# The last four convolution bursts are parted, with a set of W1 products between their halves

### What is the reference?

```python
# x: (8, 64, 256, 256) f32, HID = 256, P = 4
x = x + conv(group_norm(x, G=32))

def conv(x):
    h = gelu(einsum('bchw,oc->bohw', x, w1) + b1)        # 64 -> 256 channels
    y = einsum('bchw,oc->bohw', h, w2) + b2              # 256 -> 64 channels
    y = y.reshape(b, c, H // P, P, W // P, P).transpose(0, 2, 4, 3, 5, 1)
    yf = rfft2(y, axes=(3, 4), norm='ortho')             # in patches of 4 x 4
    yf = yf * (cweight[..., 0] + 1j * cweight[..., 1])
    y = irfft2(yf, s=(P, P), axes=(3, 4), norm='ortho')
    return y.transpose(0, 5, 1, 3, 2, 4).reshape(b, c, H, W)
```

### What was edited?

Each of the four bursts of 256 columns is issued in two calls. The first four of channels (`m == 0`, with the burst's waits) stands where the burst stood; the third set of W1 of the couple follows, then the second four (`m == 1`), whose last product gives `z_ready`, then the fourth set of W1. The eight bursts of 512 columns have one four only, and their order is as it was. The products, their operands and what they write are the same.

```diff
@@ -427,26 +427,27 @@
                 if s == SETS - 1:
                     last.then_inc(mm2_done, 1)
 
-            def convolve_burst(k, j):
+            def convolve_burst(k, j, m):
 
                 first, chunks, cl, fours = BURSTS[k]
                 n = chunks * BLK
-
-                pe.wait_ge(transposed, first + chunks)
-                pe.wait_ge(ycopied, TWO * (j + 1))
-                if k:
-
-                    pe.wait_ge(z_added, NI * k)
-                for m in range(fours):
-                    for q in range(QUARTERS):
-                        l = cl + m * QUARTERS + q
-                        for row in range(QUARTERS):
-                            i, ch = divmod(row, CH)
-                            rows = slice(row * SQ, (row + 1) * SQ)
-                            last = T.matmul(z_of(NI * k + i)[q * SQ:(q + 1) * SQ, ch, m * n:(m + 1) * n],
-                                            wconv[rows, l, ch * SQ:(ch + 1) * SQ],
-                                            channel(first, chunks, l, rows), start=True, stop=True)
-                last.then_inc(z_ready, 1)
+                if m == 0:
+
+                    pe.wait_ge(transposed, first + chunks)
+                    pe.wait_ge(ycopied, TWO * (j + 1))
+                    if k:
+
+                        pe.wait_ge(z_added, NI * k)
+                for q in range(QUARTERS):
+                    l = cl + m * QUARTERS + q
+                    for row in range(QUARTERS):
+                        i, ch = divmod(row, CH)
+                        rows = slice(row * SQ, (row + 1) * SQ)
+                        last = T.matmul(z_of(NI * k + i)[q * SQ:(q + 1) * SQ, ch, m * n:(m + 1) * n],
+                                        wconv[rows, l, ch * SQ:(ch + 1) * SQ],
+                                        channel(first, chunks, l, rows), start=True, stop=True)
+                if m == fours - 1:
+                    last.then_inc(z_ready, 1)
 
             def convolve(n):
 
@@ -501,10 +502,14 @@
             for j in BURST_PAIRS:
 
                 first = SETS * j + 6
+                k = BURST_PAIRS.index(j)
                 mm1(first)
                 mm1(first + 1)
-                convolve_burst(BURST_PAIRS.index(j), j)
+                convolve_burst(k, j, 0)
                 mm1(first + 2)
+                if BURSTS[k][3] > 1:
+
+                    convolve_burst(k, j, 1)
                 mm1(first + 3)
                 for v in range(SETS * (j + 1), SETS * (j + 2)):
                     mm2(v)
```

### What does the profiler show before the change?

The page is one execution under the profiler, slowest core; times in us unless marked ns, Lnnn a source line. Parts: engine busy times, 40 slices in busy tenths (PEclk is TensorE's granted clock), DMA queues, the critical chain, the costliest instruction groups (busy, mean ns, idle before and its releaser), DMA issues.

```text
span 315.2 us, 6559 instructions; the slowest of 8 cores (313.3 to 315.2 us)
## 1 busy us (share of the span) xinstructions
PE 265.8 (84%) x2932; PEld 108.6 (34%) x2932; DVE 165.5 (53%) x249; ACT 174.6 (55%) x167; POOL 2.2 (1%) x6
## 2 busy tenths in 40 slices
PE   0200078999999999999999999999999999999971
PEld 0000077733333333333333333333333333344461
DVE  0687989903443333444333366666666655563353
ACT  1200000088787778877778866666666666556610
POOL 0100000100000000000000000000000000000000
PEclk9999999999999999999999999999999999999978
DMA  7999999700000000000000046788778787774686
GB/s 185 309 342 341 341 348 312 266 2 0 2 0 2 0 2 3 0 2 0 2 0 2 2 141 181 252 255 262 272 259 257 257 275 243 241 255 135 203 265 269
DMA packets 12124, 51.11 MB, mean 162 GB/s; under 512 B 1344, under 2 KB 1344, under 8 KB 10176
## 3 DMA queue, kind: packets, MB, share of 16 engines
q1 hardware_dynamic: 11952, 50.34, 49.0%
q10 hardware_dynamic: 144, 0.36, 0.4%
HBM read 33.91 MB, written 16.78 MB: 161 GB/s over the span
## 4 chain that ended last, share of the span: by engine, by line
PE 79%; DMA 13%; DVE 4%; issue 1%; DVEq 1%; SPq 0%; ACT 0%
PE hps L409 35%; PE yps L425 26%; DMA image<-x 13%; PE zps L425 9%; PE yps L446 4%; PE hps L477 2%; DVE stats L359 2%; PE hps L466 1%; PE zps L446 1%; PE zps L466 1%; DVE image L338 1%; DVE image L346 0%; SPq L196 0%; DVEq L303 0%; DVE early L304 0%
## 5 line engine op out<-in xcount | busy, mean ns | idle before, releaser
L246 ACT ACTIVATE hid<-hps,small 128x1024 f32<-128x1024 f32 x127 | 138.8, 1114 | 86.5 <-PE hps L409 86.4
L409 PE MATMUL hps<-image,w1scaled 64*64 64x512 f32 x1016 | 128.0, 592 | 0.0
L338 DVE STREAM_TRANSPOSE image<-ysb 128x512 f32<-128x512 f32 x64 | 64.1, 1049 | 117.8 <-ACT ysb L256 115.3
L425 PE MATMUL yps<-hid,small 64*64 64x512 f32 x768 | 92.8, 589 | 0.0
L409 PEld LDWEIGHTS hps<-image,w1scaled 64*64 64x64 f32 x1016 | 37.4, 133 | 69.8 <-issue 65.1
L425 PEld LDWEIGHTS yps<-hid,small 64*64 64x64 f32 x768 | 29.6, 133 | 52.8 <-issue 51.3
L359 DVE BATCH_NORM_STATS2 stats<-image 128x6 f32<-128x512 f32 x64 | 39.2, 679 | 14.6 <-DMA image<-x 14.6
L477 PE MATMUL hps<-wconv 128*128 128x128 f32 x114 | 18.6, 325 | 29.2 <-DVE stats L359 29.2
L256 ACT ACTIVATE ysb<-yps,small 128x1024 f32<-128x1024 f32 x23 | 25.6, 1111 | 26.7 <-issue 26.7
L425 PE MATMUL zps<-hid,small 64*64 64x512 f32 x256 | 33.2, 589 | 0.0
L477 PEld LDWEIGHTS hps<-wconv 128*128 128x128 f32 x114 | 16.8, 222 | 32.3 <-issue 29.6
(11 more groups left out here) (39 smaller groups left out, 41.7 us busy)
## 6 DMA issues: line engine op xcount, KB each, us to landing
image<-x SPq DMA_DIRECT2D x15, 1024.0 KB, 12.3
sums<-xo SPq DMA_DIRECT2D x24, 512.0 KB, 5.7
out<-sums SPq DMA_DIRECT2D x24, 512.0 KB, 5.9
image<-xo SPq DMA_DIRECT2D x8, 512.0 KB, 6.9
out<-image SPq DMA_DIRECT2D x7, 512.0 KB, 4.2
image<-x SPq DMA_DIRECT2D x1, 512.0 KB, 11.1
image<-x SPq DMA_DIRECT2D x2, 256.0 KB, 7.8
out<-image SPq DMA_DIRECT2D x2, 256.0 KB, 3.8
```

The lines of the kernel that those rows point to most:

```text
L246: nc.scalar.activation(hid[:, u % KEPT], h_of(u), ACT.Gelu, bias=b1[:, u % SETS:u % SETS + 1]).then_inc(gelu_done, 1)
L338: V.transpose(turned(TWO * j + a), ysb[:, j % 2, a]).then_inc(transposed, 1)
L409: last = T.matmul(h[there, i], w1scaled[own, s * C:(s + 1) * C], image[own, TWO * j + a], start=True, stop=True)
L425: last = T.matmul(y[own, h], w2[there, s], hid[there, u % KEPT, i], start=s == 0, stop=s == SETS - 1)
```

### How long did it take before?

| what | value |
| --- | --- |
| median of three runs | 318.34 us (318.22 to 318.91) |
| the profiled execution | 316.93 us, span 315.2 us |
| spans of the eight cores | 313.3 to 315.2 us |
| TensorE busy in products | 265.8 us (84%) |
| ScalarE busy | 174.6 us (55%) |
| VectorE busy | 165.5 us (53%) |
| chain that ended last, by engine | TensorE 79%, DMA 13%, VectorE 4% |
| products of the bursts (L446) | 256 into zps, 15.1 us; 256 into yps, 14.9 us |
| adds of the bursts (L346) | 12 from yps, 1225 ns each; 12 from zps, 1214 ns each |

### Faster or slower?

The edit cost 1.1% of the run time.

| kernel | median | runs | ratio |
| --- | --- | --- | --- |
| before | 318.61 us (318.22 to 318.91) | 4 | 1 |
| with the change | 322.31 us (322.00 to 322.69) | 4 | 1.0114 (1.0101 to 1.0128) |

The changed kernel is 3.6 us slower (318.61 x 0.0114), within 3.2 to 4.1 us; the two medians differ by 3.70 us.

The account below looks back on a forecast made before the run. The prediction took TensorE to bound the kernel where the change acts; W2 starting 0.77 us later in each of four bursts gave 3.1 us, so 321.4 us, range 320.5 to 322.1, slower by over 0.2% at 93%.

Parts of the forecast that it names:

- TensorE bounds this stretch and the wait of W2 on the add has hardly any room: Last four bursts: the chain is TensorE work alone; add ends 249.33, W2 starts 249.76, two sets of W1 between.
- Nothing behind takes it back: After the four bursts: the 3.1 us lost stays lost, as TensorE carries the chain nearly to the end.
- 0.77 us for each burst: First set of W2 behind each parted burst: starts at 250.53 against 249.76, 0.77 us later, 3.1 us over four bursts.
- the first half to the first product of W1: Parted burst: first half starts at 246.57, W1 at 247.23, 0.07 us before the half's last pass ends at 247.30.
- one set of W1 between two bursts of small products: Between the halves: one set takes 0.89 us and entering a burst 0.11, so the second half starts at 248.23.
- the last product's modelled end to the start of the add: Behind the second half: its products end at 248.96 and VectorE's add starts at 249.00.
- the end of the add to W2: Behind VectorE's add out of yps: the add ends at 250.23 and W2 starts some 0.3 us later, at 250.53.
- the second half: Second four of channels, behind one set of W1: runs from 248.23 to 248.96.
- About 0.7 us of it is idle TensorE: Before the first set of W2: of the 0.77 us for each burst, about 0.7 is TensorE standing idle.
- The other side: Parted bursts: filled product queue sheds half of 0.34 us, add's wait proves shorter, giving 317.7 us; faster by over 0.2%: 3%.

### Why the direction and the cause were right and the time fell short

The main cause of the 3.6 us: the first products of W2 overwrite the buffer yps, and must wait until VectorE has added the convolution burst out of it. With the burst whole, two sets of W1 products (1.77 us) covered that add; with the burst parted only one set is left behind its last product. The add did not get longer (1.23 us), but TensorE now stands before it, 0.7 us in each of four couples of chunks. With the burst parted but the add cut to an eighth of its elements, the kernel was only 0.6 us slower than before, at 1.0018 of its time (1.0001 to 1.0034), and a couple took 8.59 us in place of 9.33 us. With the burst left whole and only one set of W1 behind it, it was 2.7 us slower (1.0056 to 1.0115), and a couple took 9.07 us in place of 8.45 us. So most of the cost of a couple, 0.74 of 0.88 us, is the wait, and 0.14 us is the parting itself, whose cause is open. The short add in the unparted kernel changed nothing that could be measured (0.9990 to 1.0020).

Point by point:

- *TensorE bounds this stretch and the wait of W2 on the add has hardly any room.* Right. The add ended 0.43 us before W2's first product, and W2 needs 0.14 us of that after an add, so 0.29 us was free. Counted from the burst's start, the add now begins 1.13 us later (2.66 in place of 1.53), while W2 would be ready 0.13 us later (3.32 in place of 3.19). Less the free 0.29 us that leaves 0.71 us of waiting.
- *Nothing behind takes it back.* Right. From the last start of W2 ahead of the four couples to the first behind them the time grew by 3.52 us, and the same growth is there on the other cores (core 0: from 38.98 to 42.48 us, core 3: from 38.97 to 42.49 us). From there to the end of their spans the eight cores took 33.8 to 34.7 us before (median 34.0) and 33.6 to 35.9 us with the change (median 34.6), so nothing was won back that could be seen. TensorE's granted clock is 1.00, the higher of its two levels (2.4 GHz), through this stretch in both.
- *0.77 us for each burst.* Too small: a couple grew by 0.88 us (8.45 to 9.33). This is the step that failed: the term of the sum that was mis-sized. Its parts, held against what the trace shows:
  - the first half to the first product of W1 was put at 0.66 us and took 0.74 (248.21 to 248.95). W1 was to start 0.07 us before the modelled end of the last product, as it does behind a whole burst; it started 0.01 us behind it (248.94). Why is open, as behind the second half it was 0.07 us before again (250.62, with the end at 250.69);
  - one set of W1 between two bursts of small products was put at 1.00 us and took 1.02 (248.95 to 249.97);
  - the last product's modelled end to the start of the add was put at 0.04 us and took 0.18 (250.69 to 250.87). The 0.04 was read off the whole burst (248.06 to 248.10), and did not carry over to the parted one. The bursts of 512 columns had shown 0.17 us in the kernel before (239.61 to 239.78, rows behind this list), and their last pass is issued as closely as that of a half, within 0.10 us, where the whole burst of 256 columns takes 0.21 us for it (247.46 to 247.67). That was the row to take;
  - the end of the add to W2 was put at 0.3 us and took 0.14 (252.10 to 252.24). No row was given for the 0.3. In the kernel before the starts of W2 behind an add (0.43 us, 249.33 to 249.76, and 0.31 us, 241.00 to 241.31, behind a burst of 512 columns) were held by the products ahead of them, not by the add, so they give only upper bounds;
  - from the start of W2 to the next burst a couple needs 5.30 us in place of 5.26 (9.33 less 4.03, and 8.45 less 3.19). This 0.04 was not in the sum; what it comes from is not shown.

  With the second half (0.33 us from its first to its last start, as 250.30 less 249.97, put at 0.34) the differences add up to 0.08 + 0.02 - 0.01 + 0.14 - 0.16 + 0.04 = 0.11, which is what was missing. The two largest, the late start of the add (0.14) and the hand-over that was put too long (0.16), nearly cancel, which is luck; what is left is mostly the late W1 behind the first half (0.08) and the 0.04 us that was not in the sum. Four times 0.11 is 0.45 us of the 0.9 us between the forecast of 321.4 us and the measured 322.31 us. A further 0.27 us is the kernel before itself, 318.34 us in the figures that the forecast started from and 318.61 us in the comparison. The last 0.2 us (322.31 less 318.61 is 3.70, the stretch grew by 3.52) is not located and lies within the interval of the comparison, 3.2 to 4.1 us. With the term right the sum would have been 321.9 us, within the range that ended at 322.1 us; it took the other two parts as well to leave it.
- *About 0.7 us of it is idle TensorE.* Right: 0.71 us by the product starts, 0.74 us by the pace of the couples.
- *The other side: the halves keep the product queue filled and shed part of the 0.34 us by which such a burst exceeds one of 512 columns.* This did not show as a gain, and the wait of W2 was as long as forecast, not shorter. Parting alone made a couple 0.14 us longer. In the whole burst the second four's products have a gap of their own between 247.03, where the first two start, and 247.24, where the others follow; a half has none. But the halves' stretches from the first product to W1, 0.74 and 0.65 us, add up to 1.39 us, hardly less than the 1.42 us of the whole, and the set of W1 between them takes 1.02 us, where a set in the row of two behind a whole burst takes 0.89.

The rows of the kernel before behind a burst of 512 columns, its last product and the add:

```profile
239.01 0.60 PE L446 MATMUL zps<-image,wconv 32*32 32x512 f32 x2
...
239.78 1.22 DVE L346 TENSOR_TENSOR sums<-yps,sums 128x1024 f32<-128x1024 f32 x1 [0.64 <-PE zps L446]
```

The wait for the add to start after the last product is longer than the product's modelled end suggests. The Trainium skill, on the page "TensorE: Matmul & The Clock Gate", in "The cost: per-tile semaphore tail", gives a tail of 126 ns for 16 tiles with one signal on the last. The 0.17 and 0.18 us measured here for bursts whose last pass is issued within 0.10 us lie somewhat above it and the 0.04 us of the whole burst lies below, so the measured figures are the ones to use.

The chain of the profiled execution of the changed kernel ends with a wait on a load that the kernel before does not show:

```profile
304.87 8.18 DMA image<-xo
```

It is not the change's: the profiled execution of the unparted kernel with the short add, which was as fast as before, has the same wait.

```profile
300.05 7.29 DMA image<-xo
```

### What carries over to other kernels?

Before work is moved behind a signal, look for who overwrites the buffer that the signal frees, and count what stands between the signal and that write: the slack is the start of the overwriting instruction less the end of the reader, less what the hand-over between them takes, here 0.43 less 0.14, so 0.29 us. Moving a block of 0.89 us across it costs the difference each time, here 0.60 us, and with the burst whole and one set behind it a couple lost 0.62 us. Anything that also delays the reader comes on top, as in the parted burst. Take each latency from a row in which that latency is what is waited for, and from a block of the same shape as the new one; where the row shows another limit, it gives only a bound. Breaking a block of small tiled products in two is not free either: here 0.14 us a time on an engine that was full.

An earlier add of the first half's columns while the second half is written is not a way out that was tried; the halves are different columns of the same buffers. The Trainium skill, on the page "PSUM — Partial Sum Buffer", in "PSUM bank collisions raise a hardware error", has two engines collide in one bank and quadrant even at different columns; no run here shows it.

### What did the runs show that was not expected?

- The time from the start of the burst's last product to the add differs with the way the burst is issued, for the same products of 256 columns. It is 0.43 us with the burst whole (247.67 to 248.10; 247.33 to 247.76 in the kernel with one set of W1 behind it) and 0.57 us with it parted (250.30 to 250.87). Why is open; the ends of products are modelled in these rows, and no run took this apart.
- An add that TensorE waits for hands over in 0.14 us (252.10 to 252.24; 248.99 to 249.13), and the add of 128 elements in place of 1024 took 0.29 us in place of 1.23 us.
- The first half and the second, with the same number and size of products, take 0.74 us (248.21 to 248.95) and 0.65 us (249.97 to 250.62) until W1 starts, in the changed kernel and in the parted one with the short add alike (246.66 to 247.40, 248.41 to 249.06). What the difference of 0.09 us comes from is open.
